# Shared experts inside the last attention's routing end, a shorter prefix, and reordered routing ends in a four-layer tower

**Profiler page.** The page is one execution under the profiler, slowest core; times in us unless marked ns, Lnnn a source line. Parts: engine busy times, 40 slices in busy tenths (PEclk is TensorE's granted clock), DMA queues, the critical chain, the costliest instruction groups (busy, mean ns, idle before and its releaser), DMA issues. The chain is left out here.

```text
span 3300.5 us, 48796 instructions
## 1 busy us (share of the span) xinstructions
PE 2478.9 (75%) x14025; PEld 1928.4 (58%) x14025; DVE 1845.5 (56%) x5468; ACT 1217.8 (37%) x2765; POOL 1519.8 (46%) x1434
## 2 busy tenths in 40 slices
PE   0079999999978959994469966696436598799993
PEld 0056666656656749992347756464435366579993
DVE  7878878888644651117754532676647576301114
ACT  0044334243356635541326633343112122335551
POOL 4346666665540354552121234343768246505552
PEclk9999999999989979997669978798555777899997
DMA  9599500000000117752000044000145211127776
GB/s 156 123 115 144 71 1 1 10 1 10 1 7 12 33 41 224 211 169 55 12 17 13 22 127 140 14 14 6 35 118 165 70 43 45 53 77 231 223 226 168
DMA packets 299943, 264.10 MB, mean 80 GB/s; under 512 B 49225, under 2 KB 262383, under 8 KB 299504
## 3 DMA queue, kind: packets, MB, share of 16 engines
q1 hardware_dynamic: 267904, 217.44, 29.2%
q0 software_dynamic: 23360, 39.95, 3.8%
q10 hardware_dynamic: 8496, 4.51, 0.5%
HBM read 170.11 MB, written 90.33 MB: 79 GB/s over the span
## 5 line engine op out<-in xcount | busy, mean ns | idle before, releaser
L1305 PE MATMUL l0a_ps_a<-s_zb,l0a_w 128*128 128x512 f32 x512 | 245.8, 607 | 14.0 <-DVE l0a_mid L1174 13.8
L999 POOL TENSOR_TENSOR l0a_spec<-l0a_prods 128x1024 f32<-128x1024 f32 x64 | 166.7, 2604 | 150.0 <-DVE l0a_prods L923 149.8
L2636 POOL DMA_INDIRECT returned<-l3f_ex_yout,l3f_ex_back x158 | 155.1, 982 | 65.4 <-issue 65.0
L1317 PEld LDWEIGHTS l0a_ps_o<-l0a_w,l0a_mid 128*128 128x128 f32 x1024 | 132.2, 192 | 65.7 <-issue 49.5
L2549 ACT ACTIVATE l3f_ex_mid<-l3f_ex_ps_u,l3f_ex_weights 128x256 f32<-128x256 f32 x316 | 123.7, 474 | 108.3 <-PE l3f_ex_ps_u L2506 108.2
L2566 DVE TENSOR_SCALAR l3f_ex_back<-l3f_ex_xin 128x2 int32<-128x2 f32 x79 | 13.6, 172 | 265.8 <-PE l3f_ex_ps_o L2516 265.8
L923 DVE TENSOR_TENSOR l0a_prods<-l0a_ps_a,s_kf 128x1024 f32<-128x1024 f32 x128 | 150.6, 1217 | 19.9 <-PE l0a_ps_a L833 9.7
L2400 POOL DMA_INDIRECT slots_in<-l_staged,l_to x128 | 127.0, 992 | 69.3 <-issue 42.7
L2516 PEld LDWEIGHTS l3f_ex_ps_o<-l3f_ex_weights,l3f_ex_mid 128*128 128x128 f32 x1264 | 153.5, 192 | 4.1
L2516 PE MATMUL l3f_ex_ps_o<-l3f_ex_weights,l3f_ex_mid 128*128 128x128 f32 x1264 | 153.9, 275 | 0.0
L2506 PE MATMUL l3f_ex_ps_u<-l3f_ex_xt,l3f_ex_weights 128*128 128x256 f32 x632 | 151.2, 383 | 0.0
(11 more groups left out here) (664 smaller groups left out, 6901.8 us busy)
## 6 DMA issues: line engine op xcount, KB each, us to landing
l3f_ex_weights<-in_L_ffn_packed_dram SPq DMA_DIRECT2D x79, 514.0 KB
l0f_ex_weights<-in_L_ffn_packed_dram SPq DMA_DIRECT2D x64, 514.0 KB, 3.9
slots_in<-zero SPq DMA_DIRECT2D x1, 24897.0 KB, 185.1
l1f_ex_weights<-in_L_ffn_packed_dram SPq DMA_DIRECT2D x23, 514.0 KB, 4.0
l3f_ex_xin<-slots_in SPq DMA_DIRECT2D x79, 129.0 KB, 2.2
slots_in<-zero SPq DMA_DIRECT2D x1, 8256.0 KB, 71.0
l0f_ex_xin<-slots_in SPq DMA_DIRECT2D x64, 129.0 KB, 2.2
returned<-zero SPq DMA_DIRECT2D x1, 8192.0 KB, 95.1
```

What stands on the lines that cost most here:

```text
L999: nc.gpsimd.tensor_tensor(self.spec[:, k, :, :, :].rearrange("p m g n -> p m (g n)"), pairs[:, :, 0, :], pairs[:, :, 1, :], ALU.add).then_ ...
L1305: last = nc.tensor.matmul(self.ps_u[:, t, part, :], self.w1[:, col:col + P], self.xt[:, i % 2, :], start=True, stop=True)
L1317: last = nc.tensor.matmul(self.ps_o[:, i % 2, P * g:P * g + P], self.mid[:, i % 2, m, P * g:P * g + P], self.w2[:, m, :], start=(m == 0), ...
L2636: nc.gpsimd.indirect_dma_start(core.returned[0:last_row + 1, :], bass.IndirectOffsetOnAxis(back[:, k, t:t + 1], 0), yout[:, k, t, :], None ...
```

**Old kernel.**

| what | value |
|---|---|
| time, median of 3 | 3296.63 us (3286.35 to 3296.66) |
| the profiled execution's own time | 3302.23 us |
| its span | 3300.5 us |
| TensorE busy | 2478.9 us (75%) |
| VectorE busy | 1845.5 us (56%) |
| ScalarE busy | 1217.8 us (37%) |
| GpSimd busy | 1519.8 us (46%) |
| mean granted clock of TensorE | 0.875 |

**Reference program.**

```python
K = 2.0 * einsum('hn,hnl->hl', C, exp(dtA[:, :, None] * arange(Lq))).real   # layer 0: S4 kernels
y = irfft(rfft(u, n) * rfft(K.T, n)[None], n)[:, :Lq]
...
spike(x) = floor(clip(x, 0.0, 4.0) + 0.5)                                   # layer 1: spiking attention
...
out = transpose(out, (0, 2, 1, 3)).reshape(B, T, D)                         # layer 2: entropy-gated levels,
                                                                            # then x + out @ w_out + b_out
...
_mlp(x, w1, b1, w2, b2) = gelu(x @ w1 + b1) @ w2 + b2                       # layer 3: 16 routed experts, top 4,
                                                                            # plus the mean of 2 shared experts
```

**Patch.** Five places change. The setup stage is merged into the S4 kernel stage, with its loads reordered; the inverse square root there goes from GpSimd to VectorE, and so does half of the second table's products. In the routing ends of the two softmax attentions the steps stand in another order. In the spiking attention ScalarE makes every other clip, as relu(4 - x), and the values' upper half is negated with a correcting product. Ahead of the last attention and in its routing, ScalarE applies the normalization. The projection of layer 2 adds its bias by a product and goes chunk by chunk. The shared experts' stage is gone: the class `Shared` runs in the attention's block.

```diff
@@ s4_kernels
-                stage_setup(core, ids)
...
+                def inverse_root(out, x):
+                    then(ts(ve_bits, x.bitcast(I32), 1, None, ALU.logical_shift_right))
+                    then(nc.vector.tensor_copy(half_bits, ve_bits))
+                    then(ts(out.bitcast(I32), half_bits, -1.0, float(0x5f3759df), ALU.mult, ALU.add))
+                    for _ in range(4):
+                        then(tt(squares, out, out, ALU.mult))
+                        then(tt(squares, squares, x, ALU.mult))
+                        then(ts(squares, squares, -0.5, 1.5, ALU.mult, ALU.add))
+                        then(tt(out, out, squares, ALU.mult))
...
-                dve.wait_ge(raw_in, 16 * 6)
+                dve.wait_ge(logs_in, 16 * 2)
                 exp(exps[:, :], logs[:, :])
+                dve.wait_ge(raw_in, 16 * 4)
...
+                for a in range(NA_POW // 2, NA_POW):
+                    made = times_powers(nc.vector, second[1][:, 16 * (a % 4):16 * (a % 4) + 16, :], tables, 0, 1, a)
@@ class Shared
+    def first(self, pe, n, copied):
+        c, s, M = n // self.S, n % self.S, self.M
+        if n == 0:
+            self.arrived(pe)
+        pe.wait_ge(copied, c + 1)
+        for m in range(M):
+            q = M * n + m
+            if q >= 4:
+                pe.wait_ge(self.acted, q - 3)
+            self.nc.tensor.matmul(self.up_banks[q % 4], self.w1s[:, s, P * m:P * m + P], self.xt[:, W * c:W * c + W],
+                                  start=True, stop=True).then_inc(self.up, 1)
...
+    def add(self, dve, n):
+        h = chunk(self.core.h, n // self.S)
+        if n % self.S == 0:
+            dve.wait_ge(self.normed, n // self.S + 1)
+            self.nc.vector.tensor_tensor(h, h, self.b2s[:, 0:1, :].broadcast_to((P, G, P)), ALU.add).then_inc(self.biased, 1)
+            dve.wait_ge(self.biased, n // self.S + 1)
+        dve.wait_ge(self.down, n + 1)
...
@@ Attention.run, TensorE
+                    elif self.shared:
+                        pe.wait_ge(sem["score_read"], NU)
+                        pe.wait_ge(sem["gate"], NCH)
+                        sh.first(pe, 0, route.copied)
                         route_positions(NCH - 2)
+                        sh.first(pe, 1, route.copied)
+                        pe.wait_ge(sem["o"], B)
+                        sh.second(pe, 0)
                         turn_routed(NCH - 1)
+                        sh.first(pe, 2, route.copied)
                         route_logits(NCH - 1)
+                        sh.second(pe, 1)
+                        sh.first(pe, 3, route.copied)
+                        sh.second(pe, 2)
                         route_positions(NCH - 1)
...
+                        for n in range(5, sh.N):
+                            sh.first(pe, n, route.copied)
+                            sh.second(pe, n - 1)
@@ Attention.run, GpSimd
+                        for b in range(B - when["behind"], B - 3 * G):
+                            send(b)
                         norm.rstd(pool, NCH - 2, 0)
-                        for b in range(B - when["behind"], B - when["behind"] + 4):
+                        for b in range(B - 3 * G, B - 2 * G):
                             send(b)
                         norm.rstd(pool, NCH - 1, 1)
@@ stage_l1_attn
+                            nc.scalar.activation(att[:, 1, :, :], bank4(ps_s[:, 1, :]), ACT.Relu, bias=four[:, 0:1],
+                                                 scale=-1.0).then_inc(sem["att_high"], 1)
...
-                        if n < NU:
+                        if n < NU and n % 2 == 0:
                             clip(n)
@@ l2_out
+                    nc.tensor.matmul(ps_o[:, c % 2, :], one[:, :], bias[:, :, :].broadcast_to((1, G, P)), start=True, stop=False)
...
+                residual(0)
+                scale(0)
+                residual(1)
+                for c in range(NCH):
+                    route.pick(dve, c)
+                    route.index(dve, c)
+                    route.choose(dve, c)
+                    route.count(dve, c)
+                    if c + 1 < NCH:
+                        scale(c + 1)
+                    route.place(dve, c)
+                    if c + 2 < NCH:
+                        residual(c + 2)
@@ stage_l2_to_l3
-        stage_shared(core, "l3f_sh", scatter, xt, ins["L3_ffn_se_w1"], ins["L3_ffn_se_b1"], ins["L3_ffn_se_w2"],
-                     ins["L3_ffn_se_b2"], 2)
```

More of the change, by code:

```diff
@@ L120, in flat @@
     return ap.rearrange("p a b -> p (a b)")
[L123 to L152, removed]
 def stage_norm(core, name, src=None, dst=None, rows=None):
@@ L255, in s4_kernels @@
         rows_in, first_made, second_made = (st.sem(n) for n in ("rows_in", "first_made", "second_made"))
-        stats_done, var_done, rstd_done, shift_done, x_done = (st.sem(n) for n in (
-            "stats_done", "var_done", "rstd_done", "shift_done", "x_done"))
+        stats_done, shift_done, x_done = (st.sem(n) for n in ("stats_done", "shift_done", "x_done"))
+        logs_in, ids_in, const_in, tri_in, const_set, cast = (st.sem(n) for n in (
+            "logs_in", "ids_in", "const_in", "tri_in", "const_set", "cast"))
+        tri = st.sb("tri", [P, P])
+        ve_bits = small[:, 10 * B:12 * B].bitcast(I32)
+        half_bits, squares = small[:, 12 * B:14 * B], small[:, 14 * B:16 * B]
         first = flat(tmp[:, :, :]).rearrange("p (l n) -> p l n", n=PAIR)
@@ L271, in _ @@
                 pool.wait_ge(first_made, 1)
[L272 to L277, removed]
+                for a in range(NA_POW // 2):
+                    last = times_powers(nc.gpsimd, second[0][:, 16 * a:16 * a + 16, :], tables, 0, 1, a)
@@ L284, in _ @@
+                with nc.allow_non_contiguous_dma("token ids, one column per sequence"):
+                    sp.dma_start(ids[:, :], ins["x"].rearrange("b s -> s b")).then_inc(ids_in, 16)
+                for k, name in enumerate(("s4_A_imag", "s4_C_re", "s4_C_im")):
+                    sp.dma_start(raw[:, k, :].rearrange("p (l n) -> p l n", n=NS),
                                  ins["L0_attn_" + name].rearrange("i j h n -> h (i j) n")).then_inc(raw_in, 16)
                 with nc.allow_non_contiguous_dma("one value per channel and layer"):
-                    sp.dma_start(logs[:, N:N + NL], ins["L0_attn_s4_log_dt"].rearrange("i j h -> h (i j)")).then_inc(raw_in, 16)
@@ L290, in _ @@
+                sp.wait_ge(const_set, 1)
                 start_zeroing(core, sp)
@@ L293, in _ @@
             def _(act):
+                with nc.allow_non_contiguous_dma("one value per channel and layer"):
+                    act.dma_start(logs[:, N:N + NL], ins["L0_attn_s4_log_dt"].rearrange("i j h -> h (i j)")).then_inc(logs_in, 16)
                 act.wait_ge(arg_done, 1)
@@ L441, in _ @@
                                                     op0=ALU.mult, op1=ALU.mult))
+                dve.wait_ge(rows_in, 16 * B)
+                for b in range(B):
+                    made = nc.vector.bn_stats(stats[:, b, :], core.h[:, b, :])
+                made.then_inc(stats_done, 1)
+                dve.wait_ge(stats_done, 1)
+                for b in range(B):
+                    made = nc.vector.bn_aggr(mv[:, b, :], stats[:, b, :])
+                then(made)
+                then(ts(ve[:, 0, :], mv[:, :, 1], EPS, None, ALU.add),
+                     ts(ve[:, 1, :], mv[:, :, 1], 1.0 + EPS, EPS * EPS, ALU.mult, ALU.add))
+                inverse_root(flat(rs[:, :, :]), flat(ve[:, :, :]))
+                nc.vector.scalar_tensor_tensor(out=shift[:, :, :], in0=mv[:, :, 0].unsqueeze(1).broadcast_to((P, 2, B)), scalar=-1.0,
+                                               in1=rs[:, :, :], op0=ALU.mult, op1=ALU.mult).then_inc(shift_done, 1)
                 for table, size in ((zb, NB_POW), (za, NA_POW)):
@@ L1353, with __init__, load, arrived @@
                "count": (2, 2), "positions": (4, 2), "place": (6, 2), "behind": 12}
+class Shared:
+    def __init__(self, core, st, xt, w1, b1, w2, b2, experts, normed, mid, up_banks, down_banks):
+        self.core, self.nc, self.xt, self.normed = core, core.nc, xt, normed
+        self.w1, self.b1, self.w2, self.b2 = w1, b1, w2, b2
+        self.mid, self.up_banks, self.down_banks = mid, up_banks, down_banks
+        S, M = experts, w1.shape[2] // P
+        self.S, self.M, self.N = S, M, experts * NCH
+        self.w1s, self.w2s = st.sb("sh_w1", [P, S, M * P]), st.sb("sh_w2", [P, S, M, P])
+        self.b1s, self.b2s = st.sb("sh_b1", [P, S, M]), st.sb("sh_b2", [P, S, P])
+        self.loaded, self.mean_bias, self.biased = st.sem("sh_loaded"), st.sem("sh_mean_bias"), st.sem("sh_biased")
+        self.up, self.acted, self.down, self.added = (st.sem("sh_" + n) for n in ("up", "acted", "down", "added"))
+    def load(self, sp):
+        for k in range(self.S):
+            sp.dma_start(self.w1s[:, k, :], self.w1[k]).then_inc(self.loaded, 16)
```

(192 more changed lines are left out.)

296 lines of the change are left out of this document (113 added, 183 removed).

**Effect.** Change in run time: -1.5%.

The changed kernel takes 3247.48 us (median of 4, 3244.0 to 3260.12) against 3296.64 us before (median of 4): 49.2 us less, ratio 0.9854 with a 95% interval of 0.9835 to 0.9872. The two profiled executions lie further apart, 3302.23 us (above all four timed ones) and 3244.2 us (the second fastest of its four), so a ledger made from the traces adds up to 58 us and not to 49.

The account below looks back on a forecast made before the run. No one engine was taken to bound the kernel; each touched stage has its own limit. Terms 16 + 12 + 9 + 8 + 32 = 77 us, about 73 after handovers, off 3296.6: 3224 us, between 3198 and 3252.

Parts of the forecast that it names:

- largest term: Last attention's routing end: the shared experts' work runs from the last scores on and hides TensorE's idle 31.6 us; 29 us counted.
- The prefix: Start of the kernel: VectorE starts about 9 us sooner and waits for GpSimd go, netting 7 us; sum 16 us.
- the sum of the waits that go: Kernel's start: VectorE's 15.2 us of waits for GpSimd go, against products and a root of about 8.5 us: 7 us.
- The routing ends of the two softmax attentions: First two routed attentions: sends go ahead of GpSimd's 6.89 us idle time; 6 us for one, 3 us for the other.
- The spiking attention: There, half the clips go to ScalarE, VectorE falls to about 50 us, TensorE's chain becomes the limit: 12 us.
- The projection of layer 2: There, GpSimd's first send starts about 8 us sooner, with the bias on TensorE and one chunk first; the end follows.
- The last attention itself: In the last attention, VectorE's scores no longer share with two normalizations: 3 us more.
- The way to the other side: Shared experts: gaps keep the clock near 0.57, 111 us of products take some 195, ending near 3308 us; slower: chance 0.02.
- handovers: Whole kernel: some loss between engines or stages, taking the summed 77 us down to about 73 us.

**Why the prediction came out as it did.**

Three terms first: a root is the inverse square root that a normalization needs, a send is an indirect transfer of 128 rows that GpSimd issues, and slots are the places that a chunk's rows are sent to.

The prediction was a gain of about 73 us, to 3224 us within 3198 to 3252; the gain was 49, to 3247.5, close to the upper bound. Its largest term held, and two others failed.

**The main cause.** The kernel became 49 us faster chiefly because the shared experts' products, about 111 us of TensorE work that needs nothing of the routing's end, now run while VectorE and ScalarE work off the last routed chunks. Before, TensorE was busy 4.1 of 33 us there, at a granted clock of 0.50 (the lower of its two levels, 1.2 GHz); now the stretch from the last value product to the first routed expert is 125.0 us long in all three traces that have it, with 116.4 us busy at 0.97, where it was 152.5. With the shared experts back in a stage of their own the kernel took 3274.2 us instead of 3247.5. With them kept in the attention's block, but begun only after the routing end, it took 3271.5. So it is the overlap that pays; giving up the separate stage is worth the other 3.8 us of the 28.7 in the traces. The prediction counted 29 us for this step, all as hidden idle time: right in mechanism and near in sum, but hidden idle time gave 24.9, and that a term it didn't have made up 3.8 is luck.

The Trainium skill (TensorE: Matmul & The Clock Gate, "What's actually happening") says that the array runs at half its clock by default and that activity lifts this. The trace agrees in level: 0.50 in the bare routing end, 0.97 when it was filled.

**The prefix: predicted 16 us, measured 5.7** (5.7 to 7.0 in the three traces with this code unaltered). The step that failed is the sum of the waits that go, which left out a wait that comes. Each term it had was about right. VectorE's first work came 10.7 us sooner (9 were counted), the waits of 10.70 and 4.54 us for GpSimd went, and the four products and the root cost 4.6 and 4.7 us (8.5 were counted). But the change moves the statistics of the token rows from 130 us to the place where VectorE arrives at 48.3 us, and the rows were not there until 61: a wait of 12.74 us on the same chain. Moved behind the power tables again, the statistics found their rows, the first S4 product came at 165.0 us instead of 178.8, and the kernel took 3236.0 us. The prediction read which engine the old waits were for and didn't ask when the data of a block moved ahead by 70 us would be there.

Why the rows come so late is a second fact: GpSimd had issued the last of the 32 gathers by 50.6 us, but with 33 MB of zero fills issued from 25 us on, the statistics could start only 10.5 us later. With the fills held back until the rows had come, it was 1.6 us (50.4 to 52.03), and the first S4 product came at 169.7 us. The Trainium skill (DMA: Bandwidth & Descriptors, "Queues, rings and completion order") says that a DMA engine takes turns between its queues packet by packet; a gather beside a bulk fill would then wait its turns. The runs agree that the fill delays the gathers, by about 9 us; they don't show the turns themselves.

**The routing ends of the two softmax attentions: predicted 9 us, measured -0.9 and -0.2.** This step failed whole: in the five traces with the new order the two stretches take 42.8 to 43.4 and 33.7 to 34.3 us, against 42.4 and 33.5 before. It took GpSimd's idle time of 6.89 us ahead of a root, in the first of the two, for time on the critical path. The sends did go ahead of the roots, and GpSimd now idles later instead: 4.61 us ahead of its last eight sends in the first of the two, until VectorE has their slots. From residual to slots the last chunk's own chain (statistics, root on GpSimd, scaling, transposition, logits, picks, positions, slots) took 18.3 us before and 19.5 after (1200.99 to 1219.28, and 1195.08 to 1214.62), and after it only the last eight sends remain. Before, GpSimd's backlog held those sends back by just 1.9 us behind their slots (1219.28 to 1221.17), so that was all a shorter backlog could give there. In the second of the two it could give nothing: the last four sends had waited 2.58 us for their slots already. This is read from the traces; no run tried the order by itself, and why the chain grew by 1.2 us stays open.

**The spiking attention: predicted 12 us, measured 11.3.** In five traces it is 9.4 to 13.5. Half of the clips went to ScalarE. From the first to the last value product it took 67.4 us instead of 78.1, with ScalarE busy 36.4 us instead of 18.1 and VectorE 55.3 instead of 67.6. The prediction had VectorE fall to about 50 us and TensorE's chain become the limit; VectorE stayed the busiest engine (TensorE 51.4 us), and which wait limits the stretch now was not tried. So the size was right, and this step of the reasoning is not shown. No run isolates this part.

**The projection of layer 2: predicted 8 us, measured 3.7** (3.7 to 4.0 in five traces), counted from TensorE's first transposition in that stage. The first send came 19.4 us after it instead of 25.0 (2288.65 to 2308.09, and 2308.58 to 2333.61), so 5.6 us sooner and not 8. And six roots now stand between the sends instead of four, and from the first send to the next stage's first product it took 93.7 us instead of 91.9. The step missed that a root inside the train of sends lengthens it, here by about 1 us each. This too is read from the traces alone.

**The last attention itself: predicted 3 us, measured 9.8** from its first score to its last value product, with 1.8 lost just ahead of it. The direction held: two normalizations left VectorE. The five traces with this part have 184.1 to 189.9 us for the stretch, before had 196.2, so 6 to 12 us; the term was sized too low. Which of the two normalizations gave it stays open.

**The way to the other side** was that gaps would hold the clock near 0.57 over the 111 us of shared products. It didn't come about. TensorE's rows have no gap from 2763.4 us to the end of the shared products, and the granted clock was 0.93 in 2758 to 2800 us and 1.00 in the 40 us after.

The terms summed to 77 us, and 4 were taken off for handovers. Of the 77, prefix and routing ends fell short by 20 us, the projection by 4, the shared experts and the spiking attention by 2 together; the last attention exceeded its term by 7 and lost 2 ahead of it, and the stretches without a term gave 3. That leaves about 58, as the traces have it. The medians say 49. That the sum isn't further off is in part luck: the last attention's excess covers a third of what the prefix and the routing ends lacked.

**What to carry to other kernels.**

Look for work of the bottleneck engine that doesn't depend on a stage's tail, and interleave it with the tail in program order: here 25 us of hidden idle time for the same instructions, with only 3.8 us from the separate stage itself. When a block that waits for a transfer is moved earlier, find out when the transfer lands, not only what the block waited for where it stood, and what bulk traffic was issued ahead of it. Idle time of an engine that only passes results on is no gain to be booked until the chain that feeds it has been measured as well.

**What the runs showed of the hardware.**

- 32 indirect gathers of 128 rows, issued 1.25 to 1.55 us apart, released their reader 10.5 us after the last was issued while 33 MB of fills ran on the same DMA engines, and 1.6 us after it without them.
- The inverse square root of 128x64 values took GpSimd's power operation 10.59 us; nineteen dependent VectorE steps (three of set-up, four rounds of four) took 4.7 us, 0.20 to 0.23 us each.
- A bias added by a product over one row is not cheap: in layer 2's projection one bias product of 512 columns (two instructions) took 2.07 us at a granted clock of 0.50, as much as the four full products of 128 columns behind it (eight instructions, 2.08 us), so it doubled the time of this chunk's projection products. TensorE's timeline of the changed kernel:

```profile
2290.54 2.07 PE L3480 MATMUL l2o_ps_o<-l2o_bias,l2o_one 1*128 1x512 f32 x2
2292.54 2.08 PE L3482 MATMUL l2o_ps_o<-l2o_w,l2o_at 128*128 128x128 f32 x8
```
